# Feed-forward of a convolution and AFNO block: whole-chunk up and down products, and an inverse root by Newton steps on VectorE

## The edit

The last LayerNorm: ScalarE squares all seven groups into a place of their own and copies groups 1 to 6 from PSUM to SBUF, and does no Sqrt. VectorE computes the inverse root itself, in two batches (groups 0 and 1, then 2 to 6), each a chain of eleven dependent instructions: a halving, a guess on the integer bits, and three Newton steps of three. A Gelu of one column is called ahead of the squares. The three filler matmuls of `keep_busy(3)` go. `u_copy(1)` moves from ScalarE to VectorE. The first up products write banks 1 to 6, and chunks 0 and 1 are interleaved in a new order. From chunk 2 on (to chunk 6 in the final pair, to chunk 4 in the first) TensorE does all eight up products of a chunk and then all eight down products of the one before; the last up product of such a chunk waits for the output of the chunk two before it. In the first pair the taps on VectorE go 0, 2, 2, 2, 2 to chunks 0 to 4 instead of 1, 2, 2, 2, 1, and in chunks 2 to 4 the copy of the next chunk's input stands between the two taps.

```diff
-DOWN_BANKS = (7, 6, 7, 6, 7, 0, 1)
-UP_FIRST = [7, 2, 1, 3, 4, 2, 1, 3]
-UP_LAST = [2, 3, 4, 7]
-UP_BANKS = UP_FIRST + [1 + (job + 3) % 4 for job in range(len(UP_FIRST), NCH * 2 * UC - len(UP_LAST))] + UP_LAST
+DOWN_BANKS = {False: (7, 6, 7, 6, 7, 0, 1), True: (7, 6, 7, 6, 7, 6, 7)}
+UP_FIRST = [1, 2, 3, 4, 5, 6, 1, 2] + [3, 4, 5, 1, 2, 3, 4, 5]
+
+
+def whole_chunks(final):
+
+    return range(2, NCH if final else LN1_FROM)
+
+
+def up_banks(final):
+
+
+    down, banks = DOWN_BANKS[final], list(UP_FIRST)
+    for c in whole_chunks(final):
+        banks += [down[c - 1]] + [1 + (6 * (c - 2) + i) % 5 for i in range(6)] + [down[c]]
+    return banks if final else banks + [4, 1, 2, 3, 4, 1, 2, 3] + [4, 1, 2, 3, 4, 7, 2, 3]
+
+
+UP_BANKS = {final: up_banks(final) for final in (False, True)}
 U_SLOTS = 3
-U_ACT = 2
-
-LN3_ORDER = (0, 2, 1, 3, 4, 5, 6)
+U_ACT = 1
+
+
+LN3_BATCHES = ((0, 2), (2, 7))
+NEWTON_STEPS = 3
...
-NEXT_TAPS = (1, 2, 2, 2, 1, 0, 0)
+NEXT_TAPS = (0, 2, 2, 2, 2, 0, 0)
...
+        x4_sq = big[:, 1, :, :].rearrange("p u t -> p (u t)").rearrange("p (g c) -> p g c", c=BANK)
...
-                        if g == 4:
-                            u_transposes(0)
-                    keep_busy(3)
+                    u_transposes(0)
                     def up(c, jobs):
                         for j in jobs:
                             job, (u, b) = c * 2 * UC + j, divmod(j, 2)
-                            if UP_BANKS[job] in UP_BANKS[:job]:
-                                pe.wait_ge(gelu_out, job - UP_BANKS[:job][::-1].index(UP_BANKS[job]))
-                            elif UP_BANKS[job] < NT // 4:
-                                pe.wait_ge(ln3_out, LN3_ORDER.index(UP_BANKS[job]) + 1)
-                            if job >= len(UP_BANKS) - len(UP_LAST) and UP_BANKS[job] in DOWN_BANKS:
+                            if banks[job] in banks[:job]:
+                                pe.wait_ge(gelu_out, last_up(banks[job], job))
+                            elif banks[job] < NT // 4:
+                                pe.wait_ge(x4_kept, banks[job])
+                            if c in whole_chunks(final) and j == 2 * UC - 1:
+                                pe.wait_ge(o_out, c - 1)
+                            elif c == NCH - 1 and banks[job] == 7:
                                 pe.wait_ge(o_out, 5)
                             if j == 0:
                                 wait_u(pe, c)
...
-                    for c in range(NCH):
+                    up(0, range(4))
+                    u_transposes(1)
+                    up(0, range(4, 8))
+                    for half in range(2):
+                        for u in (2 * half, 2 * half + 1):
+                            down(0, u)
+                        up(1, range(4 * half, 4 * half + 4))
+                        if half == 0:
+                            u_transposes(2)
+                    for c in whole_chunks(final):
+                        up(c, range(2 * UC))
+                        if c + 1 < NCH:
+                            u_transposes(c + 1)
+                        for u in range(UC):
+                            down(c - 1, u)
+                    for c in range(whole_chunks(final)[-1] + 1, NCH):
                         for half in range(2):
                             us = (2 * half, 2 * half + 1)
                             for u in us:
...
                     def ln3_square(g):
                         act.wait_ge(x4_mm, g + 1)
-                        if g >= 2:
-                            act.wait_ge(ln3_sum, g - 1)
-                        act.activation(sq[0:T2, g % 2, :], bank(g, BANK, T2), ACT.Square, scale=C ** -0.5).then_inc(ln3_sq, 1)
+                        act.activation(x4_sq[0:T2, g, :], bank(g, BANK, T2), ACT.Square, scale=C ** -0.5).then_inc(ln3_sq, 1)
+
+                    def x4_copy(g):
+
+                        act.activation(tk[0:T2, g * BANK:(g + 1) * BANK], bank(g, BANK, T2), ACT.Copy).then_inc(x4_kept, 1)
                     def u_copy(c):
...
                         act.activation(u_sb[:, c % U_SLOTS, :], bank(XT_BANK, CH), ACT.Copy).then_inc(u_act, 1)
-                    for g in range(NT // 4 + 1):
-                        if g < NT // 4:
-                            ln3_square(g)
+                    act.activation(gelu_ready[:, :], eps[:, :], ACT.Gelu)
+                    for g in range(NT // 4):
+                        ln3_square(g)
+                        if g == NT // 4 - 1:
+                            u_copy(0)
                         if g >= 1:
-                            act.wait_ge(ln3_sum, g)
-                            deviations(act, g - 1, g, ln3_std)
-                        if g == 4:
-                            u_copy(0)
+                            x4_copy(g)
                     for c in range(NCH):
+                        if c == 1:
+                            act.wait_ge(ln3_sum, NT // 4)
                         if c >= 2:
                             act.wait_ge(down_mm, c - 1)
                         for j in range(2 * UC):
                             job = c * 2 * UC + j
                             act.wait_ge(up_mm, job + 1)
-                            act.activation(m_hid[:, c % 2, j, :], bank(UP_BANKS[job], CH), ACT.Gelu,
+                            act.activation(m_hid[:, c % 2, j, :], bank(banks[job], CH), ACT.Gelu,
                                            bias=up_b[:, j // 2:j // 2 + 1]).then_inc(gelu_out, 1)
-                            if j == 3 and c + 1 < U_ACT:
-                                u_copy(c + 1)
...
                     def ln3_squares_sum(g):
                         dve.wait_ge(ln3_sq, g + 1)
-                        squares_sum(dve, g, sq[0:T2, g % 2, :], ln3_sum)
+                        squares_sum(dve, g, x4_sq[0:T2, g, :], ln3_sum)
+
+                    def ln3_inverses(batch):
+
+
+                        first, last = LN3_BATCHES[batch]
+                        at = slice(first * 8, last * 8)
+                        half, y, prod = (a[0:T2, at] for a in (ln_half, ln_rstd, ln_prod))
+                        guesses = batch * (2 + 3 * NEWTON_STEPS - 1)
+                        dve.wait_ge(ln3_sum, last)
+                        dve.tensor_scalar(half, ln_sum[0:T2, at], EPS, -0.5, ALU.add, ALU.mult).then_inc(ln3_guess, 1)
+                        dve.wait_ge(ln3_guess, guesses + 1)
+                        dve.tensor_scalar(y.bitcast(I32), half.bitcast(I32), -0.5, float(0x5f3759df - 0x40400000),
+                                          ALU.mult, ALU.add).then_inc(ln3_guess, 1)
+                        for step in range(NEWTON_STEPS):
+                            done = guesses + 2 + 3 * step
+                            dve.wait_ge(ln3_guess, done)
+                            dve.tensor_tensor(prod, half, y, ALU.mult).then_inc(ln3_guess, 1)
+                            dve.wait_ge(ln3_guess, done + 1)
+                            dve.tensor_tensor(prod, prod, y, ALU.mult).then_inc(ln3_guess, 1)
+                            dve.wait_ge(ln3_guess, done + 2)
+                            dve.scalar_tensor_tensor(y, prod, 1.5, y, ALU.add, ALU.mult)\
+                               .then_inc(ln3_guess if step < NEWTON_STEPS - 1 else ln3_rstd, 1)
                     def ln3_norm(g):
-                        dve.wait_ge(ln3_std, g + 1)
-                        inverses(dve, g, g + 1, ln3_rstd)
-                        dve.wait_ge(ln3_rstd, LN3_ORDER.index(g) + 1)
+                        to = tk[0:T2, g * BANK:(g + 1) * BANK].rearrange("p (n c) -> p n c", c=C)
+                        dve.wait_ge(ln3_rstd, 1 if g < LN3_BATCHES[0][1] else 2)
+                        if g >= 1:
+                            dve.wait_ge(x4_kept, g)
                         dve.tensor_tensor(
-                            tk[0:T2, g * BANK:(g + 1) * BANK].rearrange("p (n c) -> p n c", c=C),
-                            bank(g, BANK, T2).rearrange("p (n c) -> p n c", c=C),
+                            to, to if g >= 1 else bank(g, BANK, T2).rearrange("p (n c) -> p n c", c=C),
                             ln_rstd[0:T2, g * 8:(g + 1) * 8].unsqueeze(2).broadcast_to([T2, 8, C]), ALU.mult)\
                            .then_inc(ln3_out, 1)
...
-
-                    for g in range(NT // 4):
+                        dve.tensor_tensor(ostage[:, at], bank(down_banks[c], CH), ostage[:, at], ALU.add).then_inc(o_out, 1)
+
+
+                    for g in range(*LN3_BATCHES[0]):
                         ln3_squares_sum(g)
-                        if g == 1:
-                            ln3_norm(0)
-                    for g in LN3_ORDER[1:]:
+                    ln3_inverses(0)
+                    for g in range(*LN3_BATCHES[0]):
                         ln3_norm(g)
+                    for g in range(*LN3_BATCHES[1]):
+                        ln3_squares_sum(g)
+                    u_copy(1)
+                    ln3_inverses(1)
+                    for g in range(*LN3_BATCHES[1]):
```

(43 more changed lines are left out.)

## The program it belongs to

```python
x = _ln(x, n3_g, n3_b)
h = jax.nn.gelu(x @ w_up.T + b_up, approximate=False)   # 64 -> 512
x = x + h @ w_down.T + b_down                            # 512 -> 64
```

## Baseline

| | value |
|---|---|
| median of 3 runs | 387.08 us |
| the profiled execution, its own time | 387.42 us |
| its span on the slowest core (core 6) | 385.6 us (all cores 381.4 to 385.6) |
| TensorE matmul busy | 354.7 us (92%) |
| VectorE busy | 233.7 us (61%) |
| ScalarE busy | 222.7 us (58%) |
| GpSimd busy | 102.8 us (27%) |
| mean granted TensorE clock, core 6 | 0.973 of full speed |
| up products, 224 records | 55.5 us busy, mean 565 ns |
| down products, 224 records | 47.4 us busy, mean 550 ns |
| Gelu, 112 | 62.5 us busy, mean 635 ns |

### One profiled run, no edit

One profiled execution on the slowest core, in us unless ns is written; L12 is line 12 of the kernel. 1 busy time (PEld: TensorE's weight loads), 2 busy tenths in 40 slices (PEclk: granted clock), 3 DMA queues, 4 the chain that ended last, 5 costly groups with the idle time before them and its releaser, 6 DMA issues. The chain is left out here.

```text
span 385.6 us, 7106 instructions; the slowest of 8 cores (381.4 to 385.6 us)
## 1 busy us (share of the span) xinstructions
PE 354.7 (92%) x2758; PEld 230.1 (60%) x2758; DVE 233.7 (61%) x396; ACT 222.7 (58%) x466; POOL 102.8 (27%) x111
## 2 busy tenths in 40 slices
PE   0976979999999899999999989999999899999996
PEld 0675976225998678433354677224999688433332
DVE  3904535886678895889743824887578895611111
ACT  1544745775237954856554644876136974865662
POOL 2750000000000689999950000000000580101000
PEclk9975989999999999999999989999999999999999
DMA  7521046100000000000101005200000000000111
GB/s 193 187 60 37 1 167 146 30 2 0 3 0 0 3 1 2 0 2 0 71 3 48 26 25 120 56 0 2 2 3 0 2 1 2 0 3 0 71 49 48
DMA packets 5521, 13.15 MB, mean 34 GB/s; under 512 B 1008, under 2 KB 4336, under 8 KB 5232
## 3 DMA queue, kind: packets, MB, share of 16 engines
q1 hardware_dynamic: 5488, 12.70, 11.4%
HBM read 5.24 MB, written 3.21 MB: 22 GB/s over the span
## 5 line engine op out<-in xcount | busy, mean ns | idle before, releaser
L1285 ACT ACTIVATE big<-ps,up_b 128x448 f32<-128x448 f32 x112 | 62.5, 635 | 38.1 <-PE ps L1102 38.0
L1102 PE MATMUL ps<-u_sb,up_w 64*128 64x448 f32 x224 | 55.5, 565 | 0.1
L1514 POOL MEMSET tk<- 112x8 f32 x14 | 1.6, 112 | 181.3 <-PE ps L1029 181.3
L1117 PE MATMUL ps<-big,kept_w 128*64 128x448 f32 x224 | 47.4, 550 | 0.0
L478 DVE TENSOR_REDUCE ln_sum<-sq 112x8 f32<-112x512 f32 x42 | 28.4, 681 | 26.9 <-ACT sq L713 16.4
L1329 DVE TENSOR_SCALAR big<-ps,kept_w 128x392 f32<-128x392 f32 (+1 forms) x64 | 37.9, 635 | 10.5 <-PE ps L923 9.7
L1172 ACT ACTIVATE big<-ps,kept_w 128x392 f32<-128x392 f32 (+1 forms) x64 | 34.8, 595 | 15.2 <-PE ps L923 13.6
L1102 PEld LDWEIGHTS ps<-u_sb,up_w 64*128 64x128 f32 x224 | 20.8, 186 | 32.4 <-ACT big L1285 15.3
L923 PE MATMUL ps<-parts,l_w 32*128 32x392 f32 (+1 forms) x256 | 33.1, 550 | 0.0
L474 DVE SCALAR_TENSOR_TENSOR x<-xin,first_w,x 128x880 f32<-128x880 f32 (+4 forms) x14 | 30.9, 2208 | 0.4
L1006 PE MATMUL ps<-kv_w,flat 128*112 128x256 f32 x112 | 29.3, 383 | 1.1 <-ACT flat L1240 1.0
(11 more groups left out here) (148 smaller groups left out, 656.6 us busy)
## 6 DMA issues: line engine op xcount, KB each, us to landing
parts<-parts SPq DMA_DIRECT2D x24, 98.0 KB, 2.2
xin<-in_x_dram SPq DMA_DIRECT2D x1, 1568.0 KB, 9.3
out_dram<-ostage SPq DMA_DIRECT2D x2, 672.0 KB, 3.0
big<-in_prep_dram SPq DMA_DIRECT2D x1, 1089.0 KB, 12.7
x<-parts SPq DMA_DIRECT2D x16, 56.0 KB, 2.0
parts<-parts SPq DMA_DIRECT2D x8, 112.0 KB, 2.3
out_dram<-ostage SPq DMA_DIRECT2D x2, 448.0 KB, 2.5
out_dram<-ostage SPq DMA_DIRECT2D x4, 224.0 KB, 1.9
```

The lines of the kernel that those rows point to most:

```text
L1102: pe.matmul(bank(UP_BANKS[job], CH), up_w[rows, u * P:(u + 1) * P], u_sb[rows, c % U_SLOTS, :], start=True, stop=True).then_inc(up_mm, 1)
L1117: mm = pe.matmul(ps[b * C:(b + 1) * C, DOWN_BANKS[c], 0:CH], wt["w_down"][:, u * C:(u + 1) * C], m_hid[:, c % 2, 2 * u + b, :], start=(u = ...
L1285: act.activation(m_hid[:, c % 2, j, :], bank(UP_BANKS[job], CH), ACT.Gelu, bias=up_b[:, j // 2:j // 2 + 1]).then_inc(gelu_out, 1)
```

## Measured

Change in run time: +0.77%.

The changed kernel takes 389.67 us (median of 4 runs, 389.37 to 390.18), the kernel before 386.79 us in the same comparison. The ratio is 1.0077, with a 95% interval of 1.0051 to 1.0102: 2.9 us slower, where 6 us faster was forecast.

The account below looks back on a forecast made before the run. TensorE was taken to bound the feed-forward. From 387.1 us, 5.1 for the final pair and 0.9 for the first were subtracted, giving 381.1 us, range 379.0 to 384.0.

Parts of the forecast that it names:

- Whole chunks save 0.35 us in each of five chunks of the final pair, 1.8 us.: Final pair's steady chunks: halving TensorE's switches between up and down products, four to two, saves some 0.35 us per chunk, 1.8 in all.
- The ramp of the final pair gives 3.3 us.: Final pair's start: early table load and banks freed by copies bring chunk 0's down products to their end about 3.3 us earlier.
- The first Newton chain takes eleven small steps, some 2.5 us: Last LayerNorm on VectorE: eleven steps of about 0.19 us and a gap, so up products still start near 329.4 us.
- VectorE's taps begin 4.4 us later, and the first pair gains 0.9 us.: First pair: VectorE's eight taps start about 4.4 us later, yet work ends near 192.5 us, before the next LayerNorm's 193.4; gain 0.9.
- The strongest way to a slower kernel: without the fillers the clock drops.: Both ramps: TensorE idles, clock halves for 10 us of the final pair's work, costing about 10 us, 391 us; chance of slower 0.04.

## Looking back

### Why the prediction was wrong

**The main cause.** The change moves VectorE's work for the last LayerNorm from operands in PSUM to operands in SBUF, and adds two chains of eleven such operations. In the first pair GpSimd runs convolution taps at the same time, and its SBUF instructions hold these operations off. VectorE needs 21.8 us from the first sum to the last product of that ramp, against 15.1 in the final pair, where GpSimd has no taps. TensorE waits 1.23 us for the late products and 1.20 us for the output of chunk 0, which stands behind two of VectorE's late taps, and the next LayerNorm starts 5.0 us later than before the change. With the four of GpSimd's taps that run in the ramp left out, the changed kernel took 382.83 us instead of 389.67; with all eight left out 380.97; the kernel before, with all eight left out, took 386.54 against 387.10. By the durations in the two pairs, the two chains lost 3.2 us and the products read from SBUF 2.9; no run put only one of them back.

**"Whole chunks save 0.35 us in each of five chunks of the final pair, 1.8 us."** Right in kind, too large: a chunk went from 7.25 to 7.04 us, 0.21 each, 1.05 in all, and the stage behind the ramp gained 0.8. The saving was worked out from 24 records in a row that were all down products. Sixteen down records now take 3.16 us, twice eight took 3.32; for sixteen up records it is 3.35 against 3.42. By the list of banks the seventh up product shares its bank with the second of the same chunk and waits for that Gelu, which could hold them up; it was not tried alone.

**"The ramp of the final pair gives 3.3 us."** Nearly right; by the forecast's own terms (up products from 329.4, 11 us from there, 343.9 before) it would be 3.5. Up products began 8.1 us behind the first x4 product, as before the change, where 7.8 was counted. Chunk 0's down products were done 22.24 us behind the first x4 product before (321.64 to 343.88), and at the same point of the work TensorE is now at 19.3 us (327.08 to 346.4), a gain of 2.9. The early table load, the free banks and the first chain of 2.3 us (330.47 to 332.74) came as forecast. The stage gave 3.7 us in all, and with the change in the final pair alone the kernel took 383.82 us against 387.10, 3.3 less, where 5.1 were forecast for this pair.

**"The first Newton chain takes eleven small steps, some 2.5 us", used for both pairs.** This is the step that failed: for the first pair it put at nothing what GpSimd costs these steps. There the first chain took 4.3 us (151.30 to 155.58), the SBUF product behind it 1.83 instead of 0.68, the second chain 4.0 instead of 2.8, and the five products 4.86 instead of 3.10. With 0.5 us more of waiting for TensorE's transposes that is all of the 6.7 us of difference to the final pair. The forecast's durations came from reciprocals, and before the change these (0.19 us) and the products that read PSUM (0.69 us) ran beside GpSimd's taps without growing.

**"VectorE's taps begin 4.4 us later, and the first pair gains 0.9 us."** They began 11.0 us later (24.05 us behind the first x4 product, 13.03 before), 6.6 more than forecast, and the next LayerNorm started 5.0 us later instead of 0.9 earlier. The forecast also had that LayerNorm wait for VectorE. In the trace VectorE has no long idle time any more, and its last output ahead of the LayerNorm ends 0.8 us before it; what had made TensorE late were its waits of 2.10, 1.23 and 1.20 us for VectorE further ahead. With the ramp's taps of GpSimd left out, VectorE's taps began 4.5 us later (17.49), as forecast, and the next LayerNorm started 44.5 us behind the first x4 product, against 46.1 before the change: without the hold-up the pair gains 1.6 us, more than the 0.9 that were forecast.

**"The strongest way to a slower kernel: without the fillers the clock drops."** It did drop in a ramp, but in the first pair's and not in the final pair's, where the forecast had looked for it, and it was not what cost the time there. With fillers put back the clock held at 1.00 and the next LayerNorm began at the same 51.0 us, because TensorE then waited 4.10 us for VectorE instead of 1.23. The forecast named no other way to a slower kernel, and GpSimd was not in it.

**The rest of the 2.9 us.** The first pair's 5.0 us and the final pair's 3.7 make 1.3. To that comes a dip of the clock between the pairs, of 1.7 us, which the forecast did not have: in the profiled executions it shows on all eight cores after the change and on one of eight before (29 records of the same product took 5.02 us instead of 3.35, behind the same wait of 1.9 us). What brings it to every core stays open.

### What to carry to other kernels

Before moving a VectorE operand from PSUM to SBUF, look at what GpSimd does at that moment in every place where the code runs: the same line took 0.17 us in one loop pass and 1.52 in the other. A duration read from a row holds for the operands and the neighbours that the row had. When a clock dip and a wait stand together, put filler work into the gap and read the next mark behind it; if the wait only grows by what the clock gave back, the clock was a symptom. And compare the stages on every core, not only on the slowest: the slowest core before the change already had the dip between the pairs, so that the two slowest cores hid what seven others lost.

### What the runs showed of the hardware

- A VectorE operation of 16 columns between SBUF tensors takes 0.17 us alone and up to 1.52 us beside a GpSimd product of 880 columns. A product of 512 columns took 0.68 alone and 1.83 beside one. The same product with one operand in PSUM took 0.69 us beside GpSimd in the same ramp.
- GpSimd's `TENSOR_SCALAR` of 880 columns (2.49 us) held VectorE off only in its first 1.0 us in this ramp: dependent steps of 0.17 us with two SBUF inputs then ran beside it from 153.95 on. The same came again behind the `TENSOR_SCALAR` of 163.93, where the step held off ended at 164.97.
- It goes both ways: GpSimd's `TENSOR_SCALAR` of a tap takes 2.5 us in the ramp and 4.5 to 4.65 us beside VectorE's taps, and VectorE's taps of 2200 columns take 2.5 to 3.67 us.
- TensorE's granted clock went to its lower level after waits of 2.10 and 0.72 us close together in the first pair, and held in the final pair after a wait of 1.04 us and full work before it. Between the pairs the same wait of 1.9 us and the same work had either level: 29 records took 3.35 us on seven cores before the change, and 5.02 us on the eighth and on all eight after it.
